# Seven exponential buffers instead of four, and GpSimd's additions by two heads in a computed order

### What does this kernel compute?

```python
def _L0_attn_ref(hidden_states, w_qkv, b_qkv, w_dense, b_dense):
    qkv = jnp.einsum('bsh,oh->bso', hidden_states, w_qkv) + b_qkv      # 32 heads, 8 groups of keys, head 32
    ...                                                                 # rope on q and k
    scores = jnp.einsum('bqhd,bkhd->bhqk', q, k) * SM_SCALE
    scores = jnp.where(mask[None, None], scores, jnp.finfo(scores.dtype).min)
    # mask: causal, and blocks of 64: 16 local ones and every 8th
    probs = jax.nn.softmax(scores, axis=-1)
    ctx = jnp.einsum('bhqk,bkhd->bqhd', probs, v).reshape(B, S, HIDDEN)
    return jnp.einsum('bsh,oh->bso', ctx, w_dense) + b_dense
x = x + _layernorm(_L0_attn_ref(_layernorm(x), ...))
x = x + _layernorm(_L0_ffn_ref(_layernorm(x), ...))                     # dense 1024x1024, router, top 2 of 8 LoRA experts
```

### Which lines change?

Three more buffers for exponentials are made: two lie in the tiles that the last stage uses for the attention's output and the inverse sums, and one in the tiles for the high and low parts of its operand. The last unit doesn't use the first two of them, and the loads into those tiles wait until their last readers are done. A slot takes the buffer that was used longest ago. GpSimd's additions go by two heads where a piece is wider than 256 columns, the first addition of a unit comes as two halves, and at the time the program is built a function with durations in it decides how many additions stand ahead of the masks of each slot.

```diff
-        self.o = [sb(f"ctx_t{i}", [P, KC, P]) for i in range(2)]
-        self.inv = [sb(f"inv{i}", [P, KC, P]) for i in range(2)]
+        lent = sb("ctx_lent", [P, 4, KC * P])
+        tiles = [lent[:, i].rearrange("p (k s) -> p k s", k=KC) for i in range(4)]
+        self.o, self.inv = tiles[:2], tiles[2:]
...
+        with nc.sbuf_tensor("ctx_spare", [P, QPG, TG], F32) as spare:
+            pass
...
+        self.spare = [t.rearrange("p a n -> p (a n)").rearrange("p (h s) -> p h s", h=QPG)
+                      for t in (lent[:, 0:2], lent[:, 2:4])] + [spare[:]]
...
+def steps_of_sums(slots, phase0):
+    steps = []
+    for gs, (w, pieces, role) in enumerate(slots):
+        if role == TAKEN and gs == phase0[w] + 1:
+            steps += [(gs, "two", heads) for heads in (FIRST_HALF, SECOND_HALF)]
+            if pieces[0][1] > 0:
+                steps.append((gs, "copy", WHOLE))
+        elif role == POOLED:
+            for n, (_, start, _, end, _) in enumerate(pieces):
+                steps += [(gs, n, heads) for heads in ((FIRST_HALF, SECOND_HALF) if end - start > 256 else (WHOLE,))]
+    return steps
+
+def place_adds(slots, phase0, items_in, chunks, steps, added_by, before):
...
+    for k, (w, pieces, role) in enumerate(slots):
+        burst = began + 0.45 + 0.000451 * (QPG * columns(k + 1) + sum(
+            chunk_columns(unit, c) for what, unit, c in items_in[k] if what == "chunk"))
+        masks = sum(mask_time(w, piece, role) for piece in pieces)
+        due = 0 if before[k] is None else added_by[before[k]]
+        if w > 0 and k == phase0[w] + 1:
+            due = max(due, added_by[phase0[w] - 1])
+        while done < len(steps) and steps[done][0] < k:
+            gs, n, heads = steps[done]
+            end = max(now, ready[gs]) + step_time(gs, n, heads)
+            if done >= due and gs > k - 5 and (not masks or end > ready[k] and end + masks > burst - 0.1):
+                break
+            now, done = end, done + 1
...
+        counts.append(done)
...
+    LENT = (4, 5)
+    held = [None] * 7
+    buffer, before = [], []
+    for gs, (w, _, _) in enumerate(slots):
+        free = [b for b in range(len(held)) if w < UNITS - 1 or b not in LENT]
+        b = min(free, key=lambda b: -1 if held[b] is None else held[b])
+        buffer.append(b)
+        before.append(held[b])
+        held[b] = gs
...
-        probs = [sb(f"probs{i}", [P, QPG, TG]) for i in range(4)]
+        probs = [sb(f"probs{i}", [P, QPG, TG])[:] for i in range(4)] + context.spare
...
+                        for b in LENT:
+                            sp.wait_ge(weighed, held[b] + 1)
+                            sp.wait_ge(added, added_by[held[b]])
...
-            fix(0)
-            for k, (w, pieces, role) in enumerate(slots):
-                parts = len(pieces) if role == POOLED else 0
-                before = parts - 1 if w % UPB < 2 and parts > 1 else parts
-                for n in range(before):
-                    add(k, n)
-                if k + 1 < NPH:
-                    fix(k + 1)
-                for n in range(before, parts):
-                    add(k, n)
-                if k == phase0[w]:
-                    add_first_two(k)
-                if job_at(k) is not None:
-                    split_low(job_at(k))
+            for k in range(NPH):
+                for i in range(adds_before[k - 1] if k else 0, adds_before[k]):
+                    add(i)
+                fix(k)
+                if k > 0 and job_at(k - 1) is not None:
+                    split_low(job_at(k - 1))
+            for i in range(adds_before[NPH - 1], len(adds)):
+                add(i)
...
-                if gs >= 4 and h == 0:
-                    act.wait_ge(weighed, gs - 3)
-                    if slots[gs - 4][2] != WEIGHED:
-                        act.wait_ge(added, added_by[gs - 4])
+                if before[gs] is not None and h == 0:
+                    act.wait_ge(weighed, before[gs] + 1)
+                    if slots[before[gs]][2] != WEIGHED:
+                        act.wait_ge(added, added_by[before[gs]])
```

More of the change, by code:

```diff
@@ L670, in phases_of, with keys_of, is_fixed @@
     return phases
+def keys_of(piece, role):
+    key, start, mid, end, at = piece
+    return slice(P // 2 if mid == start and role == WEIGHED else 0, P)
+def is_fixed(w, piece, role):
+    key, start, mid, end, at = piece
+    return key >= (w % UPB) * TPG or end > mid and keys_of(piece, role).start == 0
+WHOLE, FIRST_HALF, SECOND_HALF = slice(0, QPG), slice(0, QPG // 2), slice(QPG // 2, QPG)
+def steps_of_sums(slots, phase0):
[9 more added lines that the diff above has]
+    return steps
@@ new lines, in place_adds, with chunk_columns, step_time, mask_time @@
+def place_adds(slots, phase0, items_in, chunks, steps, added_by, before):
+    columns = lambda k: sum(end - start for _, start, _, end, _ in slots[k][1]) if k < len(slots) else 0
+    def chunk_columns(w, c):
+        tl, h, seg = chunks[w % UPB][c]
+        return (QPG * BLOCK * edge_blocks(w % UPB) if h is None
+                else max_segments(w % UPB * TPG + tl)[seg][1])
+    def step_time(gs, n, heads):
+        _, pieces, _ = slots[gs]
+        if n == "copy":
+            return 0.6
+        _, start, _, end, _ = pieces[0 if n == "two" else n]
+        return 0.06 + (heads.stop - heads.start) * (end - start) * 0.00222
+    def mask_time(w, piece, role):
+        key, _, mid, end, _ = piece
+        if not is_fixed(w, piece, role):
+            return 0.0
+        return 0.64 if key >= (w % UPB) * TPG else 0.12 + 0.004 * (end - mid)
+    done, counts, now, began, ready = 0, [], 0.0, 0.0, [0.0] * (len(slots) + 1)
+    for k, (w, pieces, role) in enumerate(slots):
[11 more added lines that the diff above has]
+            now, done = end, done + 1
+        if masks:
+            now = max(now, ready[k]) + masks
+            burst = max(burst, now + 0.1)
+        counts.append(done)
+        passes = (2 if role == WEIGHED else 1) * columns(k) + (TG if w > 0 and k == phase0[w] + 1 else 0)
+        began = burst + 0.11 + 0.00172 * passes
+        ready[k + 1] = max(burst + 0.55, ready[k] + 0.05 + 0.00404 * columns(k + 1))
+    return counts
@@ L688, in attend @@
     chunk0 = [0, *itertools.accumulate(len(CHUNKS[w % UPB]) for w in range(UNITS))]
[L690 to L697, removed]
+    LENT = (4, 5)
[7 more added lines that the diff above has]
+        held[b] = gs
     fix0 = [0, *itertools.accumulate(sum(is_fixed(w, piece, role) for piece in pieces)
                                     for w, pieces, role in slots)]
[L701 to L708, removed]
+    adds = steps_of_sums(slots, phase0)
+    added_by = [sum(step[0] <= gs for step in adds) for gs in range(NPH)]
+    for w in range(UNITS):
+        added_by[phase0[w]] = added_by[phase0[w] + 1]
+    adds_before = place_adds(slots, phase0, items_in, CHUNKS, adds, added_by, before)
     items = prelude + [item for phase in items_in for item in phase]
@@ L940, in fix @@
                     if key >= (w % UPB) * TPG:
-                        p = probs[gs % 4][:, :, at:at + P]
+                        p = probs[buffer[gs]][:, :, at:at + P]
                         pool.affine_select(out=p, in_=p, compare_op=ALU.is_ge, fill=0.0, base=0,
@@ L945, in fix @@
                     else:
-                        p = probs[gs % 4][:, :, at + mid - start:at + end - start]
+                        p = probs[buffer[gs]][:, :, at + mid - start:at + end - start]
                         pool.affine_select(out=p, in_=p, compare_op=ALU.is_ge, fill=0.0, base=-BLOCK,
@@ L949, in fix, with add @@
                                            ).then_inc(fix_done, 1)
-            def add_first_two(gs):
-                w = slots[gs][0]
+            def add(i):
+                gs, n, heads = adds[i]
+                w, pieces, _ = slots[gs]
                 into = total[w % 2]
[L955 to L974, removed]
-            fix(0)
@@ L977, in _ @@
-            for k, (w, pieces, role) in enumerate(slots):
-                parts = len(pieces) if role == POOLED else 0
-                before = parts - 1 if w % UPB < 2 and parts > 1 else parts
-                for n in range(before):
-                    add(k, n)
-                if k + 1 < NPH:
-                    fix(k + 1)
-                for n in range(before, parts):
-                    add(k, n)
-                if k == phase0[w]:
-                    add_first_two(k)
-                if job_at(k) is not None:
-                    split_low(job_at(k))
+                split = i > 0 and WHOLE not in (heads, adds[i - 1][2])
@@ new lines, in add @@
+                pool.wait_ge(exp_done, gs * QPG + heads.stop)
+                pool.wait_ge(fix_done, fix0[gs + 1])
+                if n == "two":
+                    start = pieces[0][1]
+                    if w >= 2:
+                        pool.wait_ge(weighed, phase0[w - 1] + 2)
```

(16 more changed lines are left out.)

### What did one profiled run look like?

How to read it: one execution, slowest core, us unless ns; L and a number is a source line. 1 busy time by engine, 2 the same in 40 slices (tenths; PEclk the granted TensorE clock), 3 DMA queues, 4 the chain that set the end, 5 groups by cost and what they waited for, 6 DMA issues and landing times. The chain is left out here.

```text
span 3172.2 us, 50811 instructions
## 1 busy us (share of the span) xinstructions
PE 3067.4 (97%) x18656; PEld 2166.8 (68%) x18656; DVE 2028.6 (64%) x4894; ACT 1329.5 (42%) x2535; POOL 1703.2 (54%) x1043
## 2 busy tenths in 40 slices
PE   6999999799999999999999999999789999999997
PEld 5888888655555555555555555555479999999996
DVE  7766776476666666676666766676255555555554
ACT  3222222146666666666666666666411111111111
POOL 2222222258888888888888888888612222222221
PEclk9999999889999999999999999999999999999998
DMA  5333332422212322223212322221163333222231
GB/s 179 124 113 122 121 128 74 119 59 74 62 45 70 82 58 59 63 70 81 60 39 73 79 69 57 55 69 53 51 207 80 80 80 80 80 80 80 80 80 40
DMA packets 213896, 259.85 MB, mean 82 GB/s; under 512 B 48144, under 2 KB 131472, under 8 KB 213648
## 3 DMA queue, kind: packets, MB, share of 16 engines
q1 hardware_dynamic: 213648, 256.61, 28.5%
HBM read 165.78 MB, written 90.24 MB: 81 GB/s over the span
## 5 line engine op out<-in xcount | busy, mean ns | idle before, releaser
L1034 ACT ACTIVATE probs<-ps_s 128x512 f32<-128x512 f32 (+2 forms) x1856 | 945.2, 577 | 505.0 <-PE ps_s L1157 474.7
L974 POOL TENSOR_TENSOR total<-total,probs 128x2048 f32<-128x2048 f32 (+6 forms) x288 | 810.1, 2813 | 29.1 <-POOL total L960 3.0
L1157 PE MATMUL ps_s<-qp,kp 97*128 97x512 f32 (+3 forms) x2368 | 758.6, 365 | 7.9 <-DMA qp<-max_row 4.5
L1157 PEld LDWEIGHTS ps_s<-qp,kp 97*128 97x128 f32 x2368 | 426.6, 191 | 284.2 <-ACT probs L1034 146.1
L1080 DVE CUSTOM_DVE_ANT_0 masked<-ps_d,mask_diag 128x512 bf16<-128x512 f32 (+3 forms) x686 | 432.4, 636 | 189.6 <-PE ps_d L1125 174.4
L1125 PE MATMUL ps_d<-kp,qp 96*128 96x512 f32 (+3 forms) x1196 | 470.7, 400 | 18.0 <-DMA ident_sb<-ident_dram 15.9
L1177 PE MATMUL ps_o<-probs,v_a 128*32 128x512 f32 (+7 forms) x4736 | 474.1, 492 | 11.6 <-POOL probs L947 5.8
L1084 DVE TENSOR_REDUCE part_max<-ps_d 128x1 f32<-128x512 f32 (+1 forms) x510 | 316.6, 621 | 147.6 <-PE ps_d L1125 145.2
L1383 POOL TENSOR_TENSOR rstd<-var_eps,minus_half_f 128x1 f32<-128x1 f32 x96 | 52.8, 550 | 552.2 <-DVE var_eps L1455 552.2
L324 POOL TENSOR_TENSOR swapped<-swapped,cos_sin 128x512 f32<-128x512 f32 x80 | 128.9, 1611 | 352.1 <-DVE swapped L413 352.1
L960 POOL TENSOR_TENSOR total<-probs 128x1536 f32<-128x1536 f32 (+1 forms) x64 | 275.0, 4297 | 42.1 <-ACT probs L1034 39.4
(11 more groups left out here) (136 smaller groups left out, 5250.2 us busy)
## 6 DMA issues: line engine op xcount, KB each, us to landing
qp<-q_hi SPq DMA_DIRECT2D x128, 256.0 KB, 3.9
xin<-x_dram SPq DMA_DIRECT2D x32, 512.0 KB, 4.2
q_hi<-hi SPq DMA_DIRECT2D x64, 256.0 KB, 2.1
q_lo<-lo SPq DMA_DIRECT2D x64, 256.0 KB, 2.4
qp<-q_lo SPq DMA_DIRECT2D x64, 256.0 KB, 4.7
o_all<-o_sb SPq DMA_DIRECT2D x64, 256.0 KB, 3.8
ctx_t<-o_all SPq DMA_DIRECT2D x32, 512.0 KB, 6.5
inv<-inv_sums SPq DMA_DIRECT2D x128, 128.0 KB, 6.1
```

The source lines that it names most:

```text
L974: pool.tensor_tensor(into, into, probs[gs % 4][:, :, at:at + end - start], ALU.add).then_inc(added, 1)
L1034: act.activation(probs[gs % 4][:, h, cols], ps_s[tile % 3][:, cols], ACT.Exp).then_inc(exp_done, 1)
L1157: mm = pe.matmul(ps_s[tile % 3][:, at:at + end - start], kp[w // UPB % 2][0:3 * HD + 1, key * P:(key + 1) * P], qp[w % 4][0:3 * HD + 1, h, ...
```

### How long did it take before?

| what | number |
|---|---|
| median of 3 runs | 3176.08 us |
| profiled execution, its own time | 3174.21 us |
| its span in the profile | 3172.2 us |
| TensorE (PE) busy | 3067.4 us, 97% |
| TensorE weight loads (PEld) busy | 2166.8 us, 68% |
| VectorE (DVE) busy | 2028.6 us, 64% |
| ScalarE (ACT) busy | 1329.5 us, 42% |
| GpSimd (POOL) busy | 1703.2 us, 54% |
| granted TensorE clock, mean | 0.983 |

### What was expected?

TensorE sets the attention's pace, so only its waits for GpSimd can go: 9 of 12.8 us visible (10.7 + 2.1) and some 5 us hidden, together 14 us, to 3162 us, with a range of 3150 to 3173 us.

### Faster or slower?

Run time went up by 0.68%.

The changed kernel takes 3196.78 us (median of 4 runs, 3194.60 to 3201.79) against 3176.07 us before: a ratio of 1.0068, with a 95% interval of 1.0050 to 1.0085. It is slower by about 21 us, where 14 us less were forecast.

The account below looks back on a forecast made before the run.

Parts of the forecast that it names:

- What bounds the attention: In the attention, TensorE sets the pace, busy 218.17 to 219.13 us of every 220; only its waits for GpSimd can shrink.
- masks placed ahead of additions, and additions half as long, should remove most of this, as GpSimd has the slack: Before the bursts with v, most of TensorE's 10.7 us idle behind GpSimd's masks goes; GpSimd has 36 to 38 of 220 free.
- The size of the gain: In the attention, 9 us of visible waits and some 5 us of hidden ones go, together 14 us, to 3162 us.
- 9 us of visible waits: Of TensorE's 12.8 us visible idle before bursts and scores in the attention, 9 us are expected to go.
- some 5 us of hidden ones: Short TensorE stalls hidden within the modelled length of the preceding matmul; some 5 us of them are expected to go.
- the visible 12.8 us: TensorE's visible idle time: 10.7 us before bursts with v plus 2.1 us before scores, put down to the exponentials.
- The end of the stage: The end of the attention stage should not move otherwise.
- The rival named for the other side: In GpSimd's computed order, wrong fixed durations hold additions back: 0.5 us in some 40 slots, about 3182 us; slower, chance 0.08.
- The 26.3 us of ScalarE's waits as nearly free: ScalarE's buffer waits for additions, 20.3 and 6.0 us, should vanish with seven buffers but are hardly on the path.
- The extra work of GpSimd as harmless: GpSimd's extra instructions fit in its slack, some 36 to 38 us of every 220 free.

### Why was the prediction wrong?

Some words for this part. The attention runs in units (512 queries of one group of keys) that come in fours, and a unit in slots of one or two key tiles. A burst is TensorE's run of products of one slot's exponentials with v, and it waits for GpSimd's masks of that slot.

**What bounds the attention: right.** The prediction said that TensorE sets the pace and that only its waits can change. Both kernels have the same TensorE busy time (3067.4 and 3066.6 us), and from 760 to 2080 us its idle time grew from 6.7 to 24.6 us, nearly the whole loss of 21 us.

**Main cause.** The new order puts GpSimd's weight split (it makes the low part of a piece of the dense weights) ahead of the first additions of a unit. It does so in the second of every four units. There the split waits for ScalarE, 57.8 us in 16 units against 1.1 us before, and the additions behind it have their inputs and stand still. Four half additions (9.5 us) then come ahead of a diagonal mask, which ends too late, and TensorE waits: 18.6 us over 15 bursts, 1.05 to 1.37 us each. With nothing but the split put back behind the first additions the kernel took 3177.5 us instead of 3196.8 us, which is 1.0009 (1.0000 to 1.0018) of the kernel before, and these bursts lost 1.3 us instead of 18.6 us. Conversely, the kernel before, with the first addition moved behind the split in the 32 units that have one (in 16 of them it comes behind a further mask by this too), took 3244.7 us, and 28.6 us of its loss lay in the other 16, which are the units of the changed kernel's loss. The Trainium skill has the rule behind it, in "PSUM — Partial Sum Buffer", section "Engine vs sequencer instructions": "ScalarE/VectorE/GpSimdE queues are strict FIFO." The traces agree with it: in one such unit the first addition starts 2.5 us after the unit's second burst when it stands behind the split, and 2.1 us before that burst when it stands ahead of it.

**The step that failed: "masks placed ahead of additions, and additions half as long, should remove most of this, as GpSimd has the slack".** "This" is TensorE's idle time before bursts whose masks stand behind long additions, 10.7 us in the three shapes that the prediction summed and 11.6 us in all; 9 us in all were to go. In the changed kernel that idle time is 27.7 us. The average slack was there and still is: in the 220 us from 760 us on GpSimd is busy for 181.73 us, against 181.45 us. But it was an average of the stage, taken for a slack at each mask. Two things lie in its way. The order decides whether the slack can be used: idle time spent in front of the split is lost for the additions. And in the computed order not every mask is ahead of the additions. In the first slot of these same units an addition of 2.39 us still stood before the mask. So what was gained a few slots earlier (3.3 us) came back there (4.9 us later, over the 16 units). With that one addition behind its mask as well, and the split put back, the kernel took 3168.1 us, 7 us less than before, and the idle time behind masks is 1.4 us. The prediction read the new order by its intent and did not follow GpSimd's instructions through one unit, though the loop in the diff has the split right behind the mask of its slot, whether or not the first additions have been placed.

**The size of the gain: not borne out either.** The sum had 9 us of visible waits and some 5 us of hidden ones, 14 us. (Its allowance for the hidden ones, the visible 12.8 us halved, would be 6.4 us; 5 us has no other ground.) The best kernel here, with the split put back and that mask ahead of its addition, gained 7 us. One reason lies in a row that the sum took at its total: of the 3.7 us before bursts of 128 columns, 3.46 us are a single wait, before the last burst of the attention.

**The end of the stage: missed.** It was to stay as it was. The new order cuts that wait of 3.46 us to 1.05 us by holding additions back, and after the last burst nothing is left to hide them: TensorE waits 5.4 us for the last total. The last burst comes 2.4 us sooner and the sum over the total 4.2 us later behind it, so the end costs 1.8 us of the loss. That was read from the traces alone; no kernel was made for it.

**The rival named for the other side: right in kind, wrong in its object.** It had fixed durations that are off, GpSimd waiting with a mask while additions are held back, new waits of 0.5 us in some 40 slots and 3182 us. GpSimd does wait with additions held back behind it, but at the weight split, which has no duration in the computed order at all, and the waits are 1.05 to 1.37 us in 15 slots. Nearer to the rival is the mask in the first slot of these units. There the function has the mask end 0.15 us before the burst, and in the trace the burst waits 0.56 us for it. The rival deserved far more than the chance of 0.08.

**The 26.3 us of ScalarE's waits as nearly free: right.** Seven buffers with the old order of GpSimd took 3175.1 us (ratio 1.0000, 0.9991 to 1.0010), though ScalarE's waits for additions fell to 6.0 us. The 5 us of hidden stalls that the sum expected from this and the masks together did not come from the buffers.

**The extra work of GpSimd as harmless: not contradicted.** Two half additions take 4.75 us where one whole took 4.57 us. The Trainium skill ("GPSIMD Engine Reference", section 3.1) gives 4497 ns for a float32 addition of 2048 elements, and this trace agrees within 2%. With the split put back, the kernel that has these 28 us more on GpSimd is within 0.2% of the kernel before. What they cost by themselves was not separated from what the new order gives back.

### What carries over to other kernels?

When an order is computed from a model, every instruction of that engine has to be in the model, with the waits it brings: one that is left out (here a 1.4 us split that waits 3 us for ScalarE) holds up all that stands behind it. Slack of an engine in a stage's average says little: follow its instructions through one period, and ask of each that waits what lies behind it ready to run. More buffers only help where the wait for a buffer is what TensorE ends up waiting for; here 20 us of such waits went, with seven buffers and GpSimd's order as it was, at no gain.

### What did the runs show that was not expected?

- The order of two kinds of instruction in GpSimd's program, with the work unchanged, was worth 19 us (3196.8 against 3177.5 us) with seven buffers and half additions, and 70 us (3244.7 against 3175.1 us) with four buffers and whole ones.
- The granted clock is 1.00 through the 1.29 us wait in the changed kernel's unit, but in the kernel with four buffers and the split ahead it is 0.50 from 787 to 790 us, after a wait of 1.20 us. What tells the two apart wasn't tried.
